# Another order of the same operations on every engine of a fused cross-attention and quantised FFN kernel

**Trace summary.** How to read it: one execution, slowest core, us unless ns; L and a number is a source line. 1 busy time by engine, 2 the same in 40 slices (tenths; PEclk the granted TensorE clock), 3 DMA queues, 4 the chain that set the end, 5 groups by cost and what they waited for, 6 DMA issues and landing times.

```text
span 63.3 us, 1161 instructions
## 1 busy us (share of the span) xinstructions
PE 53.5 (84%) x313; PEld 32.8 (52%) x316; DVE 50.4 (80%) x153; ACT 41.2 (65%) x81; POOL 43.7 (69%) x74
## 2 busy tenths in 40 slices
PE   2999999599879999397589979998993999998930
PEld 1785688398678696231424335433631652665710
DVE  4403068969999999999996999999999995896830
ACT  0085559689999995499999798574817564235000
POOL 4800002679888896889589588999999998996000
PEclk9999999999999999999999999999999999999999
DMA  0897999999981000000000000260088069997242
GB/s 0 247 238 240 376 304 409 414 419 417 407 330 64 0 10 0 0 5 0 0 0 0 0 0 5 47 129 0 0 169 163 0 126 188 184 236 257 87 170 83
DMA packets 10494, 9.06 MB, mean 143 GB/s; under 512 B 7764, under 2 KB 8916, under 8 KB 10488
## 3 DMA queue, kind: packets, MB, share of 16 engines
q1 hardware_dynamic: 10416, 8.92, 46.5%
q10 hardware_dynamic: 72, 0.07, 0.4%
HBM read 6.10 MB, written 1.05 MB: 113 GB/s over the span
## 4 chain that ended last, share of the span: by engine, by line
PE 38%; issue 20%; DVE 15%; ACT 13%; POOL 10%; POOLq 0%; DVEq 0%; ACTq 0%
PE psG L838 8%; PE psO L934 8%; PE psG L934 5%; PE psV L838 4%; ACT sil L682 4%; ACT h L659 4%; POOL prob L271 4%; PE psG L844 3%; DVE st L431 3%; DVE x_sb L426 2%; ACT L675 2%; DVE ter_gate L518 2%; ACT ter_out L643 2%; PE psW L891 2%; PE psO L903 2%
## 5 line engine op out<-in xcount | busy, mean ns | idle before, releaser
L682 ACT ACTIVATE sil<-psG,s_gv 128x1024 f32<-128x1024 f32 x8 | 8.9, 1112 | 4.0 <-PE psG L844 4.0
L540 DVE TENSOR_REDUCE pmax<-prod 128x1 f32<-128x1024 f32 x8 | 9.6, 1205 | 0.0
L838 PE MATMUL psG<-ter_gate,hT 128*128 128x512 bf16 x30 | 7.8, 378 | 1.4 <-ACT sil L682 1.2
L326 POOL TENSOR_SCALAR ph<-prod,pqs 128x1024 f16<-128x1024 f32 x7 | 7.8, 1121 | 0.6
L271 POOL TENSOR_SCALAR prob<-prob,resum 128x256 f32<-128x256 f32 x4 | 2.4, 600 | 8.0 <-DVE resum L398 8.0
L934 PE MATMUL psO<-ter_out,pT 128*128 128x256 f16 x40 | 5.2, 274 | 0.0
L318 POOL TENSOR_TENSOR res<-x_sb,bo_sb 128x512 f32<-128x512 f32 x4 | 5.0, 1270 | 0.1
L526 DVE TENSOR_TENSOR prod<-psV,sil 128x1024 f32<-128x1024 f32 x4 | 4.9, 1224 | 0.0
L733 PE MATMUL psW<-warm 128*128 128x256 bf16 x16 | 3.8, 419 | 1.2 <-DVE warm L354 1.2
L838 PEld LDWEIGHTS psG<-ter_gate,hT 128*128 128x128 bf16 x32 | 2.8, 97 | 3.9 <-issue 1.6
L393 DVE TENSOR_REDUCE nmax<-psW 128x2 f32<-128x512 f32 x4 | 2.7, 677 | 2.5 <-PE psW L764 2.5
(11 more groups left out here) (144 smaller groups left out, 148.7 us busy)
## 6 DMA issues: line engine op xcount, KB each, us to landing
x_sb<-in_x_all SPq DMA_DIRECT2D x4, 512.0 KB, 10.4
w_gate<-in_w_gate SPq DMA_DIRECT2D x2, 512.0 KB, 6.3
w_val<-in_w_val SPq DMA_DIRECT2D x2, 512.0 KB, 10.7
w_out<-in_w_out SPq DMA_DIRECT2D x2, 512.0 KB, 12.8
out_x<-res SPq DMA_DIRECT2D x8, 128.0 KB, 1.8
ctx_sb<-in_ctx_rest SPq DMA_DIRECT2D x1, 384.0 KB, 6.1
cw_sb<-in_cw SPq DMA_DIRECT2D x1, 257.0 KB, 2.7
bo_sb<-in_b_out SPq DMA_DIRECT2D x1, 128.0 KB, 12.4
```

The costliest lines, as they stand in the source:

```text
L326: nc.gpsimd.tensor_scalar(ph[:, t % PH_RING, :], prod[:, t % PROD_RING, :], pqs[:, t:t + 1], SHIFT, ALU.mult, ALU.add).then_inc(round_done ...
L540: nc.vector.tensor_reduce(pmax[:, t:t + 1], prod[:, t % PROD_RING, :], AX.X, ALU.max, apply_absolute_value=True).then_inc(pmax_done, 1)
L682: nc.scalar.activation(sil[:, t % SIL_RING, :], psG[:], ACT.Silu, scale=s_gv[:, t, 0:1]).then_inc(sil_done, 1)
L838: nc.tensor.matmul(ps[:, c * HC:(c + 1) * HC], hT[:, t, k, :], w_ter[w][:, k * HID + c * HC:k * HID + (c + 1) * HC], start=(k == 0), stop= ...
```

**Starting point.**

| | before |
|---|---|
| time, median of 3 runs | 65.07 us |
| the profiled execution: time / span | 65.23 us / 63.3 us |
| VectorE (DVE) busy | 50.4 us, 80% |
| TensorE (PE) busy | 53.5 us, 84% |
| GpSimd (POOL) busy | 43.7 us, 69% |
| ScalarE (ACT) busy | 41.2 us, 65% |
| granted TensorE clock, all 40 slices | 9 (tenths of full speed, 9 is 90% or more) |

**Reference program.**

```python
def attn(logits, ctx, Wq, bq, Wk, bk):
    query = einsum('bnc,dc->bnd', ctx, Wq) + bq
    key = einsum('bnc,dc->bnd', ctx, Wk) + bk
    a = softmax(einsum('bnd,bmd->bnm', query, key), axis=-1)
    return einsum('bln,bmn->blm', logits, a)

def bit_linear(x, w, b):
    gx = clip(max(abs(x), axis=-1, keepdims=True), 1e-05, None)
    x_q = clip(round(x * 127 / gx), -128, 127) * gx / 127
    gw = clip(mean(abs(w)), 1e-05, None)
    w_q = clip(round(w / gw), -1, 1) * gw
    return einsum('bsd,hd->bsh', x_q, w_q) + b

x = x + attn(layernorm(x), ctx, Wq, bq, Wk, bk)
h = layernorm(x)
x = x + bit_linear(silu(bit_linear(h, gate_w, gate_b)) * bit_linear(h, val_w, val_b), out_w, out_b)
```

**Modification.** The lists of all five engines and the order of the loads are permuted, and some steps change engine. The context is loaded second, ahead of the first half of the gate weights. The copies of q and k out of PSUM go almost all to VectorE (`k_out` 0 to 3, `q_out` 2 and 3), ScalarE keeps `q_out` 0 and 1. VectorE also gets `bias_last`, `clip(0, 0)` and `clip(2, 1)`, and gives `normalise(1)` and `h_round(0)` to GpSimd. ScalarE gives `normalise(3)` to GpSimd and gets `to_int(1, 0)`, `to_int(2, 0)`, `p_round(1)` and `p_round(6)` from it. `load_silu` stands ahead of `r_copy(0)` and `abs_sum(2, 1)`. No operation is added or dropped. The core of the diff:

```diff
@@ sync
-            load_first(); load_w(0, 0); load_ctx(); load_w(0, 1); load_x(0); load_x(1); load_w(1, 0)
-            load_w(1, 1); load_x(2); load_x(3); load_w(2, 0); load_bo(); load_w(2, 1); turn(0); turn(1); turn(2)
+            load_first(); load_ctx(); load_w(0, 0); load_x(0); load_w(0, 1); load_w(1, 0); load_x(1)
+            load_w(1, 1); load_x(3); load_bo(); load_w(2, 0); load_x(2); load_w(2, 1); turn(0); turn(1); turn(2)
...
@@ gpsimd
-            normalise(0); std_x(0); to_int(0, 0); bias_last(); to_int(0, 1); normalise(2); std_x2(0); std_x(1)
-            std_x(2); to_int(1, 0); h_round(1); to_int(1, 1); inverse_parts(0); centre_x(5); centre_x(6)
...
+            normalise(0); normalise(1); std_x(0); to_int(0, 1); std_x(1); normalise(2); to_int(0, 0)
+            normalise(3); std_x2(0); to_int(1, 1); h_round(0); h_round(1); std_x(2); inverse_parts(0); std_x2(1)
...
@@ vector
-            q_out(0); row_max(0); q_out(1); bias_split(0); invert_sum(0); bias_split(1); row_max(1); stats_x(0)
-            gamma_w(0); stats_x(1); row_max(2); scales_w(0); invert_sum(1); add_x(0); normalise(1); add_x(1)
-            stats_x2(0); stats_x2(1); invert_sum(2); row_max(3); mean_x2(0); mean_x2(1); stats_x(2); stats_x(3)
-            shift_x(0); h_max(0); invert_sum(3); add_x(2); gamma_w(1); scale_h(0); gamma_h(0); h_round(0)
-            shift_x(1); clip(0, 1); add_x(3); scales_w(1); add_x(4); shift_x(2); stats_x2(2); scales_h(0)
-            stats_x2(3); stats_x2(4); mean_x2(2); mean_x2(3); mean_x2(4); clip(1, 0); clip(1, 1); add_x(5)
...
+            k_out(0); bias_split(0); bias_split(1); k_out(1); bias_last(); row_max(0); row_max(1); k_out(2)
+            invert_sum(0); q_out(2); k_out(3); q_out(3); invert_sum(1); stats_x(0); row_max(2); gamma_w(0)
+            scales_w(0); stats_x(1); row_max(3); clip(0, 1); shift_x(0); invert_sum(2); add_x(0); add_x(1)
+            stats_x2(0); stats_x2(1); shift_x(1); add_x(2); mean_x2(0); mean_x2(1); invert_sum(3); stats_x2(2)
+            add_x(3); gamma_w(1); mean_x2(2); h_max(0); stats_x(2); scale_h(0); scales_w(1); stats_x(3)
+            gamma_h(0); stats_x2(3); scales_h(0); mean_x2(3); clip(1, 1); clip(1, 0); shift_x(2); add_x(4)
+            clip(0, 0); h_max(1); stats_x2(4); scale_h(1); mean_x2(4); gamma_h(1); add_x(5); scales_h(1)
...
+            p_max(0); clip(2, 1); times_value(2); scale_p(0); p_max(1); times_value(3); p_max(2); scale_p(1)
...
@@ scalar
-            k_out(0); abs_sum(0, 0); k_out(1); exps(0); k_out(2); abs_sum(0, 1); q_out(2); k_out(3); att_copy(0)
-            q_out(3); exps(1); abs_sum(1, 0); exps(2); abs_sum(1, 1); att_copy(1); centre_x2(0); centre_x2(1)
-            exps(3); att_copy(2); normalise(3); clip(0, 0); att_copy(3); h_copy(0); abs_sum(2, 0); h_copy(1)
-            centre_x2(2); centre_x2(3); centre_x2(4); r_copy(0); abs_sum(2, 1); load_silu(); silu(0)
...
+            q_out(0); q_out(1); abs_sum(0, 0); exps(0); exps(1); abs_sum(0, 1); att_copy(0); abs_sum(1, 0)
+            exps(2); att_copy(1); exps(3); abs_sum(1, 1); centre_x2(0); centre_x2(1); att_copy(2); abs_sum(2, 0)
+            to_int(1, 0); att_copy(3); h_copy(0); centre_x2(2); centre_x2(3); h_copy(1); load_silu(); r_copy(0)
+            abs_sum(2, 1); centre_x2(4); silu(0); h_copy(2); centre_x2(5); centre_x2(6); centre_x2(7); h_copy(3)
...
@@ tensor
-            project_q(0); project_k(0); keep_warm(4); energy(0); project_k(1); project_q(1); project_q(2)
-            project_k(2); energy(1); project_q(3); project_k(3); attention(0); weight_sum(0); energy(2)
...
+            project_q(0); project_k(0); project_q(1); keep_warm(4); project_k(1); energy(0); energy(1)
+            project_k(2); project_q(2); project_k(3); project_q(3); energy(2); attention(0); weight_sum(0)
...
```

More of the change, by code:

```diff
@@ L233, in store @@
                 sp.dma_start(out_t[:, t, :], res[:, t, :]).then_inc(stored, 16)
-            load_first(); load_w(0, 0); load_ctx(); load_w(0, 1); load_x(0); load_x(1); load_w(1, 0)
-            load_w(1, 1); load_x(2); load_x(3); load_w(2, 0); load_bo(); load_w(2, 1); turn(0); turn(1); turn(2)
-            turn(3); turn(4); turn(5); turn(6); store(0); store(1); store(2); store(3); store(4); store(5)
+            load_first(); load_ctx(); load_w(0, 0); load_x(0); load_w(0, 1); load_w(1, 0); load_x(1)
+            load_w(1, 1); load_x(3); load_bo(); load_w(2, 0); load_x(2); load_w(2, 1); turn(0); turn(1); turn(2)
+            turn(3); turn(4); store(0); store(1); turn(5); turn(6); store(2); store(3); store(4); store(5)
             store(6); store(7)
@@ L340, in add_residual @@
                                         ALU.add).then_inc(early_done, 1)
-            normalise(0); std_x(0); to_int(0, 0); bias_last(); to_int(0, 1); normalise(2); std_x2(0); std_x(1)
-            std_x(2); to_int(1, 0); h_round(1); to_int(1, 1); inverse_parts(0); centre_x(5); centre_x(6)
[L345 to L349, removed]
+            normalise(0); normalise(1); std_x(0); to_int(0, 1); std_x(1); normalise(2); to_int(0, 0)
+            normalise(3); std_x2(0); to_int(1, 1); h_round(0); h_round(1); std_x(2); inverse_parts(0); std_x2(1)
+            centre_x(5); centre_x(6); centre_x(7); h_round(2); h_round(3); add_bias(0); inverse_parts(1)
+            std_x2(2); h_round(4); h_round(5); to_int(2, 1); h_round(6); inverse_parts(2); add_bias(1)
+            scale_out(0); h_round(7); p_round(0); add_bias(2); add_bias(3); scale_out(1); p_round(2)
+            scale_out(3); p_round(3); scale_out(2); p_round(4); add_residual(0); add_residual(1); p_round(5)
+            scale_out(5); add_residual(2); scale_out(6); add_residual(3); add_residual(4)
         @block.vector
@@ L590, in _ @@
-            shift_x(1); clip(0, 1); add_x(3); scales_w(1); add_x(4); shift_x(2); stats_x2(2); scales_h(0)
-            stats_x2(3); stats_x2(4); mean_x2(2); mean_x2(3); mean_x2(4); clip(1, 0); clip(1, 1); add_x(5)
-            h_max(1); add_x(6); scale_h(1); stats_x2(5); gamma_h(1); add_x(7); mean_x2(5); scales_h(1)
-            stats_x2(6); stats_x2(7); mean_x2(6); gamma_w(2); mean_x2(7); times_value(0); h_max(2); h_max(3)
-            times_value(1); scale_h(2); gamma_h(2); p_max(0); scales_h(2); scale_p(0); times_value(2); p_max(1)
@@ new lines, in _ @@
+            clip(0, 0); h_max(1); stats_x2(4); scale_h(1); mean_x2(4); gamma_h(1); add_x(5); scales_h(1)
+            add_x(6); add_x(7); stats_x2(5); stats_x2(6); stats_x2(7); mean_x2(5); mean_x2(6); mean_x2(7)
+            times_value(0); h_max(2); h_max(3); gamma_w(2); scale_h(2); gamma_h(2); times_value(1); scales_h(2)
+            p_max(0); clip(2, 1); times_value(2); scale_p(0); p_max(1); times_value(3); p_max(2); scale_p(1)
+            scale_p(2); times_value(4); p_max(3); p_max(4); scale_p(3); times_value(5); scale_p(4); p_max(5)
@@ L601, in _ @@
+            times_value(6); scale_p(5); p_max(6); scale_p(6); scale_out(4); times_value_half(0)
+            times_value_half(1); p_max(7); scale_p(7); p_round_half(0); scale_out(7); p_copy_half(0)
+            p_copy_half(1); add_residual(5); add_residual(6); add_residual(7)
         @block.scalar
@@ L716, in scale_product @@
                                      bias=nmr1[:, t:t + 1]).then_inc(o_read, 1)
-            k_out(0); abs_sum(0, 0); k_out(1); exps(0); k_out(2); abs_sum(0, 1); q_out(2); k_out(3); att_copy(0)
-            q_out(3); exps(1); abs_sum(1, 0); exps(2); abs_sum(1, 1); att_copy(1); centre_x2(0); centre_x2(1)
-            exps(3); att_copy(2); normalise(3); clip(0, 0); att_copy(3); h_copy(0); abs_sum(2, 0); h_copy(1)
-            centre_x2(2); centre_x2(3); centre_x2(4); r_copy(0); abs_sum(2, 1); load_silu(); silu(0)
[L723 to L726, removed]
+            q_out(0); q_out(1); abs_sum(0, 0); exps(0); exps(1); abs_sum(0, 1); att_copy(0); abs_sum(1, 0)
+            exps(2); att_copy(1); exps(3); abs_sum(1, 1); centre_x2(0); centre_x2(1); att_copy(2); abs_sum(2, 0)
+            to_int(1, 0); att_copy(3); h_copy(0); centre_x2(2); centre_x2(3); h_copy(1); load_silu(); r_copy(0)
+            abs_sum(2, 1); centre_x2(4); silu(0); h_copy(2); centre_x2(5); centre_x2(6); centre_x2(7); h_copy(3)
+            silu(1); r_copy(1); to_int(2, 0); h_copy(4); silu(2); h_copy(5); clip(2, 0); silu(3); r_copy(2)
+            silu(4); h_copy(6); p_round(1); column_copy(); silu(5); h_copy(7); scale_product(0); silu(6)
+            scale_product(1); silu(7); scale_product(2); p_round(6); scale_product(3); scale_product(4)
+            p_round_half(1)
         @block.tensor
@@ L936, in last_product @@
                 mm.then_inc(o_done, 1)
-            project_q(0); project_k(0); keep_warm(4); energy(0); project_k(1); project_q(1); project_q(2)
-            project_k(2); energy(1); project_q(3); project_k(3); attention(0); weight_sum(0); energy(2)
[L941 to L948, removed]
+            project_q(0); project_k(0); project_q(1); keep_warm(4); project_k(1); energy(0); energy(1)
```

(9 more changed lines are left out.)

**Estimate beforehand.** The prediction took VectorE to bound the kernel from about 10 us on; about 3.5 us more work, less about 0.6 us of idle time given back, left +2.9 us, so 68.0 us, between 65.8 and 70.2.

**After the run.** Slower: a run takes 8.2% more time than it did.

The changed kernel takes 71.14 us, the median of 4 runs (69.76 to 71.9), against 65.26 us (median of 4) before. The ratio is 1.0821, with a 95% interval of 1.0718 to 1.0923: about 5.4 us slower by 65.26 us. "Slower" was right; 71.14 us lies above the range of 65.8 to 70.2.

A forecast was written before the change was run, and what follows sets the result against it.

The forecast's parts named there:

- when the biases land: First bias split on VectorE: biases expected at about the same time as before, leaving VectorE standing from about 5.5 to 9.7 us.
- the forecast's sum: VectorE's list behind 9.7 us: 4.5 us of steps added less 0.95 us given away, about 3.5 us more.
- VectorE's extra work behind 9.7 us: Five q and k copies 2.4, first row maximum 0.69, two clips 1.0, `bias_last` 0.4; less `normalise(1)` 0.61 and `h_round(0)` 0.34.
- idle time that it would win back: VectorE between 9.7 us and its last product: some 1.8 us idle, about 0.6 us perhaps given back by the lighter GpSimd list.
- The largest term that was too low: `clip(2, 1)`, newly on VectorE: counted at about 0.48 us, within 1.0 us for two clips.
- The strongest rival: Biases land by 6 us, VectorE's added work fills its idle start: about 63.4 us; faster by over 2% got 0.10.
- The silu table load: On ScalarE, 1.28 us: moves only a little and ScalarE has room, so counted as nothing.

**Why the forecast was right in its cause and too low in its size.**

**Main cause.** The new VectorE list puts the first bias split ahead of `k_out(1)` and of all row maxima. The biases land at 9.7 us in both kernels, so VectorE stands 4.29 us, the first row maximum slips from 7.82 to 11.92 us and the first exponentials from 8.94 to 12.64 us. With every list left as changed and only the bias loads issued early on the sync queue, the ratio to the kernel before falls from 1.0821 to 1.0101: 7.2 of the 8.2 points, about 4.7 of 5.4 us. With the three bias steps moved behind the first row maxima instead, and the loads left alone, the ratio is 1.0229, 5.9 points less. So the standstill sets 5.9 to 7.2 of the 8.2 points. From the first bias split to the last tile's product VectorE works 45.93 us in the changed kernel and 45.92 with the biases early, but there it starts at 6.06 us instead of 9.74.

**Right: when the biases land, and what stands for them.** The forecast read a wait of 0.23 us before the split as the landing of the biases, took it that the landing wouldn't move with the new load order, and had VectorE stand from about 5.5 to 9.7 us. It stood from 5.4 to 9.74. Behind that, the stretch up to the last tile's product grew mainly by VectorE's busy time, as the forecast's sum had it: by 4.9 of 6.95 us.

**Wrong: the sizes in the sum.** The forecast put VectorE's extra work behind 9.7 us at 3.5 us, took off 0.6 us of idle time that it would win back, and got +2.9 us; measured is about +5.4 us. From the first bias split to the last tile's product, VectorE worked 41.00 us before and 45.93 us in the changed kernel, 4.9 us more. In the changed kernel with dummy products that keep TensorE at work through the standstill, it is 45.82 us, 4.8 us more. So the work was put some 1.3 to 1.4 us too low. Its idle time in that stretch, put at 1.8 us, was 2.46 us before; with the dummy products 2.16 us are left, so 0.3 us came back and not 0.6, and in the profiled execution of the changed kernel, whose clock fell to half behind the standstill, it grew to 4.48 us. How much of this 2.0 us of added idle time an undisturbed execution has isn't shown.

**The largest term that was too low.** `clip(2, 1)` was put at about 0.48 us and takes 1.30, which is 0.8 us of the work that was missed; the rest lies in small steps. It stands right ahead of `times_value(2)`, the third gated product (silu times the value product), for which the value product of the fifth tile waits. From the second gated product to the third it is 4.66 us instead of 3.47 before. With the early biases, putting this one clip back on ScalarE brings the ratio from 1.0101 to 0.9832. So the rest of the new order is good for the time: 1.7% faster than the kernel before, once the bias wait and this clip are out of the way.

**Count or chain.** Another account would be that the late row maximum delays a chain (exponentials, normalisation, transposes, product with x) and that VectorE then idles for it. With the dummy products VectorE idles no more than before, 2.16 against 2.46 us, and that kernel still takes 1.0707 times as long, so added idle time isn't what made the loss there. The kernel before, with only the two splits moved ahead of its first maximum and with dummy products, takes 1.0564 (1.0486 to 1.0642) times as long, though the splits push only about 1.2 us of steps behind the biases. But VectorE's busy time grew by 2.2 us there, since two normalisation steps took 1.47 us instead of 0.61, and its idle time by 0.9. Whether the late chain or VectorE's longer steps set the end of that kernel stays open.

**The strongest rival** said that with the biases there by 6 us the kernel would take 63.4 us. They were there by 6.06 us when issued early, and the kernel was 1.0% slower than before; only with the clip moved as well did it take 63.73 us. With early biases the gated products start 1.14 us sooner than before; how much of that the early context gives wasn't tried alone.

**The clock** was not in the forecast. In the changed kernel TensorE idles 4.7 us, waiting for `k_out(1)`, and its granted clock then falls from 2.4 to 1.2 GHz; four energy products take 2.04 us, against 1.10 with the gap filled with dummy products. Filling it gave a ratio of 1.0707 (1.0645 to 1.077) against 1.0821 (1.0718 to 1.0923): the intervals overlap, so this part is small and its size open. In the same execution of the changed kernel the clock falls a second time, behind 1.82 us of waiting for the third gated product, and four value products take 1.86 us; with the bias steps moved behind the maxima they take 1.02 us behind a wait of 1.85 us. What this second fall costs wasn't tried alone.

**The silu table load** was counted as nothing. It takes 1.28 us as before, and the chain of waits of the changed kernel doesn't pass through it; it wasn't tried alone.

**What to carry to other kernels.**

Before a step that waits for a load is put near the head of an engine's list, look up when that load lands and what stands behind the step: here a step whose result nobody needed until 28 us held back all that stood behind it for 4.29 us. Count the work that is pushed behind the wait, but take the price of a moved step from a row in which the same neighbours run: the same clip took 0.43 us in one place and 1.30 in another. And before a loss is put down to a chain of waits, compare the engine's idle time before and after: here the busy time grew by 4.8 us and the idle time not at all once TensorE was kept at work.

**What the runs showed of the hardware.**

The same clip of 128x1024 int16 values on VectorE took 0.43 us at 21.22 us and 1.30 us at 42.60 us in the changed kernel. In the second case GpSimd was in the middle of one long step, in its timeline:

```profile
42.34 1.27 POOL L318 TENSOR_TENSOR res<-x_sb,bo_sb 128x512 f32<-128x512 f32 x1
```

The clip ended 0.3 us behind it. The kernel before has the same pair: a clip of 1.28 us from 22.06 us beside a GpSimd step from 21.88 to 23.06 us. Not every GpSimd step does this: in the changed kernel two clips took 0.73 us together at 29.57 us, within a GpSimd step of 128x4 values shown from 29.09 to 30.33 us. The Trainium skill says in "SBUF — State Buffer", section "SBUF: two separate sides", that VectorE (in its fast modes) and GpSimd share one pair of ports, which whoever starts first holds for the whole instruction while the other stands. The two long clips agree with it; the two short ones beside the step of 128x4 values don't, as far as that step's span can be trusted.

The four bias loads, 72 KB in all, were issued from 1.7 to 3.3 us on ScalarE's queue and landed between 9.2 and 10.0 us in every kernel that waited for them there; issued at the same time by the sync queue behind the context, they had landed by 6.06 us. So the moment of issue doesn't decide. Whether the place behind other loads does, or ScalarE's queue itself, isn't shown, since this run changed both. The Trainium skill says in "DMA: Bandwidth & Descriptors", section "Queues, rings and completion order", that each DMA engine takes turns between the queues that have work. If small loads got through by that, one would expect them well before 9 us here, and the last of them took 6.73 us from its issue in the changed kernel; no trace here shows in which order the DMA engines took the packets, so the reason stays open.
